# Negated scores, an earlier split of the shared weights, and a new order around the gated layer, the expert units and the shared unit

### What is the reference?

```python
x = x + L0_xattn(layernorm(x), ctx, mask)      # 16 heads over 2048 context rows
x = x + L0_attn(layernorm(x))                  # gated layer:
    # y = sigmoid(q) * cumsum(exp(k) * v) / (cumsum(exp(k)) + 1e-6)
    # u, g = split(y @ w_swiglu.T);  u * silu(g) @ w_out.T
x = x + L0_ffn(layernorm(x))                   # 8 routed experts (top 1) + 1 shared, F = 256
x = x + L1_xattn(layernorm(x), ctx)            # linear branch:
    # y = z + summary;  (y - mean(y)) / sqrt(var(y) + 1e-5) * gamma + beta
x = x + L1_attn(layernorm(x))                  # last attention, 16 heads, 4 key heads, rotary
    # p = softmax(mask(q @ k.T * 128 ** -0.5));  (p @ v) @ out_kernel
x = x + L1_ffn(layernorm(x))                   # 32 routed experts (top 6) + shared, M = 176
    # silu(x @ gate) * (x @ up) @ down, for the shared unit too
```

### What does the change do?

It has six parts. (1) In the last attention the scores are written with the opposite sign, one minimum replaces a maximum and its negation, and the exponential takes a factor of -1. (2) ACT makes the high part of the shared weights (`guSH`) two steps earlier, after the two other gate and up weights, which also come a step earlier; its two halves lie elsewhere. (3) POOL no longer adds the shift of the linear branch (DVE does, behind the residual's statistics), adds the rotary sum of the second batch's keys only after the second unit's normalisation, and splits the shared weights ahead of a norm. (4) DVE runs the first batch's residual, linear branch and normalisation ahead of the units' products. (5) The shared unit of the second batch writes its gate and up products to banks 4 and 5, and PE's program has the next step's gate products before the turn of the shared unit; the router's products of the first batch come behind an output product. (6) In the gated layer two products of the swiglu go between the steps of the second batch's values. One small load also shares another one's semaphore.

```diff
@@ loads @@
-            sp.dma_start(bv[:], a["bv"]).then_inc(in_bv, 16)
+            sp.dma_start(bv[:], a["bv"]).then_inc(in_consts, 16)
...
@@ tiles @@
-        guSH, guSL = (at(n, [P, KD, 2 * SHW], AT_CTX + i * 6 * KB, F32R) for i, n in enumerate(("guSH", "guSL")))
+        guSH, guSL = (at(n, [P, KD, 2 * SHW], AT_CTX + i * 8 * KB, F32R) for i, n in enumerate(("guSH", "guSL")))
+        SHARED6 = ps[4:6]
...
-            def shift(b):
-
-                nc.gpsimd.tensor_tensor(xn[:, b, :], x[:, b, :], rows[:, 2, :], ALU.add).then_inc(shift_ready, 1)
-
             def rope_add(r):
@@ -586,18 +583,18 @@
             norm(8, 20, 1)
-            shift(0)
             norm(9, 22, 1)
...
             norm(11, 21, 1)
-            shift(1)
             norm(12, 23, 1)
...
             norm(13, 25, 1)
-            for r in range(3, POOL_ROPES):
-                rope_add(r)
+            rope_add(3)
+            rope_add(4)
+            pool.wait_ge(norm5, 2)
+            rope_add(rope_at("k", 1))
@@ -617,9 +614,9 @@
             gate_up_low(1, 0, gu1[1], 2 * CW)
-            norm(14, 26, 1)
             pool.wait_ge(guH_ready, 3)
             nc.gpsimd.tensor_tensor(guSL[:], gush[:], guSH[:].bitcast(F32), ALU.subtract).then_inc(guL_ready, 1)
+            norm(14, 26, 1)
             down_low(0, 0, dnsh[:], SHW // P)
@@ -776,7 +773,7 @@
                     context_high(1, m)
-            act.wait_ge(in_bv, 16)
+            act.wait_ge(in_consts, 32)
             half(-1, lambda: weights_high(0), lambda: (context_high(0, 0), context_high(0, 1)))
@@ -901,7 +898,8 @@
                     act.wait_ge(gu6_done, FIRST6[step, b] if fixed else B * step + b + 1)
-                    nc.scalar.activation(sg6[:, b, 0:width], ps[2 * b][:, 0:width], ACT.Silu).then_inc(silu6_done, 1)
+                    gate = SHARED6[0] if fixed and (step, b) == (0, 1) else ps[2 * b]
+                    nc.scalar.activation(sg6[:, b, 0:width], gate[:, 0:width], ACT.Silu).then_inc(silu6_done, 1)
@@ -939,7 +937,7 @@
                         last = nc.scalar.activation(P5[:, u % 2, h, :], P5[:, u % 2, h, :], ACT.Exp,
-                                                    bias=nmax5[:, 1, u * GH + h:u * GH + h + 1],
+                                                    bias=nmax5[:, u * GH + h:u * GH + h + 1], scale=-1.0,
                                                     accum_out=sum5[:, 0, u * GH + h:u * GH + h + 1])
@@ -951,17 +949,18 @@
                     silu6(0, SHW, range(1))
-                if s == B * NKV:
-                    act.wait_ge(in_sh, 32)
-                    nc.scalar.activation(guSH[:], gush[:], ACT.Copy).then_inc(guH_ready, 1)
                 if 0 <= s - 3:
...
+                if s == B * NKV - 4:
+                    split_gate_up(1, 0, 0)
                 if s == B * NKV - 3:
-                    split_gate_up(1, 0, 0)
+                    split_gate_up(2, 1, 0)
                 if s == B * NKV - 2:
-                    split_gate_up(2, 1, 0)
+                    act.wait_ge(in_sh, 32)
+                    act.wait_ge(p5_done, PROJ5.index(("q", 6)) + 1)
+                    nc.scalar.activation(guSH[:], gush[:], ACT.Copy).then_inc(guH_ready, 1)
                 if s == B * NKV + 2:
@@ -1241,19 +1240,21 @@
-            def gated_values(b):
-                dve.wait_ge(cum_done, b + 1)
-                then(nc.vector.scalar_tensor_tensor(out=yden[:, b, :], in0=CO[b][:, D:2 * D], scalar=1e-6,
-                                                    in1=eq[:, b, :], op0=ALU.add, op1=ALU.mult))
-                then(nc.vector.reciprocal(yden[:, b, :], yden[:, b, :]))
-                nc.vector.tensor_tensor(yt[:, b, :], CO[b][:, 0:D], yden[:, b, :], ALU.mult).then_inc(xn_ready, 1)
-
             def swiglu(b, blocks):
...
                                             ALU.mult).then_inc(sw_ready, 1)
+
+            def gated_values(b):
+                dve.wait_ge(cum_done, b + 1)
+                then(nc.vector.scalar_tensor_tensor(out=yden[:, b, :], in0=CO[b][:, D:2 * D], scalar=1e-6,
+                                                    in1=eq[:, b, :], op0=ALU.add, op1=ALU.mult))
+                if b:
+                    swiglu(0, range(FB - 2, FB - 1))
+                then(nc.vector.reciprocal(yden[:, b, :], yden[:, b, :]))
+                nc.vector.tensor_tensor(yt[:, b, :], CO[b][:, 0:D], yden[:, b, :], ALU.mult).then_inc(xn_ready, 1)
@@ -1292,8 +1293,8 @@
             gated_values(1)
+            swiglu(0, range(FB - 1, FB))
             copy_batch(5, 1)
-            swiglu(0, range(6, FB))
@@ -1413,6 +1414,7 @@
                 chain_stats(x, b, 20)
+                nc.vector.tensor_tensor(xn[:, b, :], x[:, b, :], rows[:, 2, :], ALU.add)
@@ -1424,7 +1426,6 @@
                 dve.wait_ge(rstd_ready, 9 + 3 * b)
-                dve.wait_ge(shift_ready, b + 1)
                 then(nc.vector.scalar_tensor_tensor(out=x[:, b, :], in0=hx[:, b, :], scalar=rstd[:, 22 + b:23 + b],
@@ -1459,6 +1460,12 @@
                     route(1)
+                if u == NU0 - 6:
+                    residual(0)
+                if u == NU0 - 5:
+                    linear_branch(0)
+                if u == NU0 - 4:
+                    linear_sum(0)
                 if u == NU0 - 3:
@@ -1466,12 +1473,6 @@
                     down_low0(DOWN_LOWS0[u])
-                if u == NU0 - 6:
-                    residual(0)
-                if u == NU0 - 5:
-                    linear_branch(0)
-                if u == NU0 - 4:
-                    linear_sum(0)
                 if u == NU0 - 2:
@@ -1542,11 +1543,9 @@
                 then(nc.vector.scalar_tensor_tensor(
-                    out=P5[:, u % 2], in0=ps[4][:].rearrange("p (h k) -> p h k", h=GH), scalar=SCALE,
-                    in1=causal.unsqueeze(1).broadcast_to([P, GH, P]), op0=ALU.mult, op1=ALU.add))
-                then(nc.vector.reduce_max(nmax5[:, 0, u * GH:(u + 1) * GH], P5[:, u % 2], AX.X))
-                nc.vector.tensor_scalar(nmax5[:, 1, u * GH:(u + 1) * GH], nmax5[:, 0, u * GH:(u + 1) * GH], -1.0, None,
-                                        ALU.mult).then_inc(soft5, 1)
+                    out=P5[:, u % 2], in0=ps[4][:].rearrange("p (h k) -> p h k", h=GH), scalar=-SCALE,
+                    in1=causal.unsqueeze(1).broadcast_to([P, GH, P]), op0=ALU.mult, op1=ALU.subtract))
+                nc.vector.tensor_reduce(nmax5[:, u * GH:(u + 1) * GH], P5[:, u % 2], AX.X, ALU.min).then_inc(soft5, 1)
@@ -1582,7 +1581,9 @@
                     if e is None:
-                        last = nc.vector.tensor_tensor(h6[:, b, IT * M1 - SHW:IT * M1], ps[2 * b + 1][:, 0:SHW],
+                        if b:
+                            dve.wait_ge(up6_done, 1)
+                        last = nc.vector.tensor_tensor(h6[:, b, IT * M1 - SHW:IT * M1], (SHARED6 if b else ps)[1][:, 0:SHW],
                                                        sg6[:, b, :], ALU.mult)
@@ -1982,7 +1983,7 @@
             spread_reciprocals(n)
-            pe.wait_ge(in_consts, 16)
+            pe.wait_ge(in_consts, 32)
             cumulate(0)
@@ -2022,8 +2023,8 @@
             swiglu(0, 7)
+            swiglu_out(0, 6)
             turn_batch(yt, 5, 1)
-            swiglu_out(0, 6)
             swiglu_out(0, 7)
@@ -2134,23 +2135,33 @@
-            def gate_up6(step, b, par, width):
+            def gate_up6(step, b, par, width, parts=range(2), banks=None):
                 fixed = isinstance(step, int) and step < 2
...
                 elif step:
-                    pe.wait_ge(h6_ready, FIRST6[0, b])
+                    if not b:
+                        pe.wait_ge(h6_ready, FIRST6[0, b])
                 else:
...
                 tokens = slice(b * P, (b + 1) * P)
-                for i in range(2):
+                shared_last = banks is not None
+                banks = banks or ps[2 * b:2 * b + 2]
+                for i in parts:
+                    if shared_last and i:
+                        pe.wait_ge(tanh1_done, 2)
                     part = slice(i * width, (i + 1) * width)
-                    last = product3(ps[2 * b + i][:, 0:width],
+                    last = product3(banks[i][:, 0:width],
                                     [(xH[:, k, tokens], xL[:, k, tokens], high[:, k, part], low[:, k, part])
                                      for k in range(KD)], True, True)
-                last.then_inc(gu6_done, 1)
+                    if i == 0 and shared_last:
+                        last.then_inc(gu6_done, 1)
+                if shared_last:
+                    last.then_inc(up6_done, 1)
+                elif 1 in parts:
+                    last.then_inc(gu6_done, 1)
@@ -2232,9 +2243,6 @@
                     last.then_inc(s5_done, 1)
-                if s == B * NKV + 1:
-                    pe.wait_ge(xT_ready, 10)
-                    logits1(0)
                 if s == B * NKV + 3:
@@ -2248,6 +2256,9 @@
                         last.then_inc(proj_done, 1)
+                if s == B * NKV + 1:
```

(16 more changed lines are left out.)

### Where does the old version spend its time?

How to read it: one execution, slowest core, us unless ns; L and a number is a source line. 1 busy time by engine, 2 the same in 40 slices (tenths; PEclk the granted TensorE clock), 3 DMA queues, 4 the chain that set the end, 5 groups by cost and what they waited for, 6 DMA issues and landing times.

```text
span 643.4 us, 9341 instructions
## 1 busy us (share of the span) xinstructions
PE 616.0 (96%) x3112; PEld 465.2 (72%) x3112; DVE 468.7 (73%) x884; ACT 327.5 (51%) x753; POOL 391.8 (61%) x278
## 2 busy tenths in 40 slices
PE   8998998999999999999999999999989898999997
PEld 6665566668676686766867378878547578999997
DVE  6699888888998889888898955756796855333333
ACT  3655925818257182571823425474345644555552
POOL 2867798798767777577774702291331413877772
PEclk9999999999999999999999999999999979999999
DMA  8800000001000023002310033400380101545400
GB/s 306 314 1 1 0 2 1 1 0 34 2 0 2 2 97 165 0 2 79 155 45 1 0 150 162 194 4 1 118 357 1 46 5 58 203 140 197 150 14 16
DMA packets 12521, 48.62 MB, mean 76 GB/s; under 512 B 1856, under 2 KB 2240, under 8 KB 11200
## 3 DMA queue, kind: packets, MB, share of 16 engines
q1 hardware_dynamic: 12192, 47.58, 19.9%
q10 hardware_dynamic: 288, 0.53, 0.3%
HBM read 47.84 MB, written 0.26 MB: 75 GB/s over the span
## 4 chain that ended last, share of the span: by engine, by line
PE 69%; DVE 12%; POOL 8%; ACT 5%; issue 4%; DMA 1%; SPq 0%; DVEq 0%; POOLq 0%; ACTq 0%
PE ps L1784 11%; PE ps L2061 7%; PE ps L2063 7%; PE ps L2062 7%; POOL psums L510 6%; PE ps L1772 3%; PE ps L1773 3%; PE ps L1771 3%; PE ps L2247 2%; PE ps L1688 2%; PE ps L2054 2%; PE ps L1754 2%; PE ps L1729 2%; PE ps L1728 2%; PE ps L1730 2%
## 5 line engine op out<-in xcount | busy, mean ns | idle before, releaser
L510 POOL TENSOR_TENSOR psums<-psums,S 128x512 f32<-128x512 f32 x108 | 142.6, 1321 | 14.6 <-POOL psums L510 0.4
L1784 PE MATMUL ps<-S,V 128*128 128x512 f32 x256 | 129.0, 592 | 0.3 <-ACT S L717 0.3
L1085 DVE SCALAR_TENSOR_TENSOR S<-ps,krstd,maskT 128x512 f32<-128x512 f32 x128 | 95.5, 748 | 25.1 <-PE ps L1773 21.4
L1771 PE MATMUL ps<-QH,KH 128*128 128x512 f32 x128 | 91.9, 718 | 1.0 <-DVE S L1085 1.0
L1111 DVE TENSOR_TENSOR S<-S,ps 128x512 f32<-128x512 f32 x128 | 79.1, 679 | 9.3 <-PE ps L1797 9.3
L605 POOL TENSOR_TENSOR guL<-gu,guH 128x1408 fp32r<-128x1408 f32 x16 | 51.4, 3214 | 48.6 <-ACT guH L889 48.6
L717 ACT ACTIVATE S<-S 128x512 f32<-128x512 f32 x128 | 73.1, 636 | 7.0 <-DVE S L1111 7.0
L1075 DVE TENSOR_TENSOR ps<-ps,S 128x512 f32<-128x512 f32 x104 | 71.6, 688 | 0.0
L1590 DVE SCALAR_TENSOR_TENSOR h<-ps,comb,sg 128x176 f32<-128x176 f32 x64 | 22.7, 397 | 60.5 <-ACT sg L904 60.4
L494 POOL TENSOR_TENSOR KL<-K,KH 128x512 fp32r<-128x512 f32 x32 | 41.9, 1309 | 28.1 <-ACT K L654 20.6
L1784 PEld LDWEIGHTS ps<-S,V 128*128 128x128 f32 x256 | 46.4, 189 | 14.6 <-issue 5.0
(11 more groups left out here) (278 smaller groups left out, 1634.4 us busy)
## 6 DMA issues: line engine op xcount, KB each, us to landing
gu<-in_gu SPq DMA_DIRECT2D x16, 704.0 KB, 4.2
dn<-in_down SPq DMA_DIRECT2D x12, 384.0 KB, 3.1
ctxF<-in_ctxT SPq DMA_DIRECT2D x8, 512.0 KB, 11.1
wo<-in_wo SPq DMA_DIRECT2D x2, 2048.0 KB, 9.8
w<-in_w SPq DMA_DIRECT2D x1, 2560.0 KB, 8.5
d<-in_d SPq DMA_DIRECT2D x1, 2304.0 KB, 15.0
wq<-in_wq SPq DMA_DIRECT2D x4, 512.0 KB, 12.2
wsw<-in_wsw SPq DMA_DIRECT2D x1, 2048.0 KB, 7.4
```

The costliest lines, as they stand in the source:

```text
L510: nc.gpsimd.tensor_tensor(psums[n % 2][:], S[:, 0, :] if j == 1 else psums[n % 2][:], S[:, j, :], ALU.add).then_inc(psum_step, 1)
L1085: nc.vector.scalar_tensor_tensor(out=S[:, j, :].rearrange("p (h q) -> p h q", h=GH), in0=SC[j % 3][:].rearrange("p (h q) -> p h q", h=GH), ...
L1771: mm(SC[j % 3][:], KH[:, keys], QH[:], start=True, stop=False)
L1784: last = mm(PO[:], V[n // 2 % 2][:, j, n % 2, :], S[:, j, :], start=(j == 0), stop=(j == NT - 1))
```

### How fast was the old version?

| what | us |
|---|---|
| median of 3 runs | 643.76 (643.67 to 644.57) |
| the profiled execution, its span in the trace | 645.22, 643.4 |
| PE busy | 616.0 (96%) |
| DVE busy | 468.7 (73%) |
| POOL busy | 391.8 (61%) |
| ACT busy | 327.5 (51%) |
| chain that ended last | PE 69%, DVE 12%, POOL 8%, ACT 5% |
| granted PE clock, slices of 16 us | 9 tenths or more in all but one, 7 tenths in the slice of 515 to 531 |
| gated layer, second batch, on the chain: cumulated sums on PE, denominators, reciprocal, values, turn | 392.28, 393.17, 393.63, 395.42, 395.90 |
| negation of the maxima (L1548) in the first seven units | 0.17 each |
| normalisation (L1535) in units 2 to 7 | 0.69 each |
| output products (L2247), eight of them, from 523.98 | 1.89 |

### What happened to the run time?

Run time went down by 1.5%.

The changed kernel takes 635.33 us (median of 4 runs, 634.63 to 635.46); the kernel before took 643.71 us in the same comparison (641.76 to 644.57). The ratio is 0.9853, 95% interval 0.9837 to 0.9869: faster by 8.4 us. Executions of one and the same kernel differ by how often PE's clock is halved for a few microseconds, so the mean granted clock of an execution (0.992 to 1.0) is given where it matters. The profiled execution of the changed kernel has a span of 633.6 us at 0.997, against 643.4 us at 0.995.

The account below looks back on a forecast made before the run. Stretches that PE fills alternate with stretches where PE waits for DVE. 5.5 - 0.35 + 1.1 + 1.3 + 0.9 + 0.8 + 0.7 = 9.95 us off 643.76 gives 633.8; with allowance 634.5, range 631 to 639.5.

Parts of the forecast that it names:

- The wait, the idle and the clock: End of the last attention: 2.1 us of PE wait and about 3.5 us of half clock should go, 5.5 us gained.
- The three measures: End of the last attention: negation dropped, split earlier, output products before the router; together they gain 5.5 us.
- The earlier split: Last attention: the split of the shared weights, moved earlier, meets the last rotary sum and costs 0.35 us more.
- Holding back one rotary sum on POOL: Last attention: the normalisation at 477.85 no longer meets POOL's adding (1.78 instead of 0.69 us before), 1.1 us gained.
- The first batch's chain ahead of the units' products: Last attention: the chain moves into DVE's idle before the units' products, some 2 us over three; 1.3 us taken.
- The separate banks of the second batch's shared unit: Second batch's shared unit: PE works through its 1.24 us wait, 0.9 us gained.
- The gated layer's order: Gated layer: the changed order gives about 0.8 us.
- The shift on DVE, the dropped negations and POOL's shorter queue: Shift moved to DVE, negations dropped, POOL's queue shorter: about 0.7 us gained together.
- clock term: End of the last attention: about 3.5 us of PE half clock should not come if PE's idle goes.

### Why was the prediction right?

The forecast was 634.5 us with a range of 631 to 639.5; the time is 635.33. The main cause of the outcome, and its largest single part, is the one it put first. DVE's negation of the row maxima took 2.29 us behind POOL's split of the shared weights (normally 0.17 us), so PE stood idle for 2.46 us, and after that it ran at half clock for more than 6 us. In the two traces this stretch is worth 5.77 us: 2.42 of idle and 3.35 of clock. On the chip, the changed kernel with the split put back to its late place takes 633.78 us, and 639.17 with the negation and the router's old place put back as well: 5.4 us for the wait and what follows it. The other parts weigh about as much together: with the wait put back the changed kernel was still 5.25 us faster than the kernel before (639.17 against 644.42 us), and the traces give these parts 5.0 us (2.13 + 1.10 + 0.90 + 0.60 + 0.28, below).

Point by point:

- The wait, the idle and the clock, forecast at 5.5 us, measured 5.77 us in the profiles (2.42 of idle where 2.1 were forecast, 3.35 of clock where 3.5 were). Right in mechanism. What the forecast did not see is that the half clock is not a fixed price. The kernel before has three of 25 executions at a granted clock of 1.0; they take 641.57 to 641.82 us, and the changed kernel's one at 1.0 takes 634.63. So about 7.0 us of the gain need no clock at all, and the difference of medians, 8.4 us, has only about 1.4 us of it, where 3.5 were forecast. Three of the changed kernel's four executions have a mean clock of 0.997 themselves, in the profiled one by a half clock at 100 to 105 us, in work that the change doesn't touch.
- The three measures were summed up as one cure. They are three cures, each enough by itself: in the kernel before, the negated scores alone took 639.73 us, the earlier split alone 640.26, the router's products behind the output products alone 640.87, against 644.39. The three falls add up to 12.3 us; the whole change, with all its other parts, gives 8.4.
- The earlier split was forecast to cost 0.35 us at the last rotary sum. It cost 0.44 us there (1.95 us instead of 1.51), but two more splits moved with it, and another rotary sum took 1.69 us instead of 0.69; the traces lose 0.56 us in that stretch. With the other two measures in place the move buys nothing: putting the splits back late made the changed kernel faster, 633.75 against 634.63 us at a clock of 1.0. The forecast counted part of the cost and did not ask whether the move was still needed.
- Holding back one rotary sum on POOL: forecast 1.1 us, measured 1.10; the normalisation took 0.69 us instead of 1.78.
- The first batch's chain ahead of the units' products: forecast 1.3 us, measured 2.13 in the traces, and with that part alone put back the kernel took 2.0 to 2.2 us more. This is the term that was sized too small: DVE's idle ahead of three products, 2.06 us together, was taken as a bound and cut down. It was PE's idle that went, 0.31 us ahead of one unit's down products and nearly all of the 1.46 us before the turn of those tokens. PE at that turn before:

```profile
453.92 0.44 PE L1935 MATMUL ps<-consts,xn 128*128 128x128 f32 x2 [1.46 <-DVE xn L1434]
```

And after:

```profile
452.15 0.44 PE L1936 MATMUL ps<-consts,xn 128*128 128x128 f32 x2
```

- The separate banks of the second batch's shared unit: forecast 0.9 us, measured 0.90.
- The gated layer's order: forecast 0.8 us. The traces show 0.97 us at the second batch's first products and 0.37 given back by the router that follows: 0.60. What gives it back is POOL: DVE has the variance for the next normalisation at 399.45 in the changed kernel, but POOL's inverse square root starts at 400.39, when POOL's split of an expert's weights ends; before, that split ended at 399.45 and the variance came after it, at 399.51.
- The shift on DVE, the dropped negations and POOL's shorter queue: forecast 0.7 us; the traces show 0.28, 0.39 and 0.21 us in three stretches of the last attention, 0.88 together.

The sum of the forecast without its clock term is 9.95 - 3.5 = 6.45 us, against about 7.0 at full clock. That the forecast came within 1 us is thus in part luck: the clock was counted 2.1 us too high, and the rest, the chain above all, 0.6 too low.

### What carries over to other kernels?

When an engine's instruction waits behind another engine's, look at what a third that waits for both can do meanwhile: giving PE its other products first was worth 3.5 us alone, where removing the wait was worth 4.1 to 4.7, since in the profile PE's idle cost more after its end (3.35 us of clock) than while it lasted (2.42 us). When several measures aim at one wait, try each alone and then take them away one by one; one of three here, with the other two in place, was only a cost. And a gain that rests on the clock has to be counted by how often the clock falls, over many executions, not from one trace.

### What did the runs show of the hardware?

A DVE instruction of 128x4 elements, 0.17 us by itself, took 2.29 to 2.31 us while POOL subtracted 128x1536 elements, and ended with POOL's instruction. Others ran on unhindered at the same time: the reduction of 128x512 at 511.57 in the kernel before took its usual 0.69 us inside the split, and so did copies out of PSUM. Instructions that add or multiply two SBUF tensors were held (1.95 us instead of 0.69 for a rotary sum). The Trainium skill, page "SBUF — State Buffer", section "SBUF: two separate sides", says that DVE and GpSimd share a pair of ports under an exclusive lock, which one side holds for its whole instruction while the other waits; it names DVE instructions in a two-port mode or with two SBUF inputs. The traces agree: the held instruction ends with the other engine's, or less than its own usual length behind it. The negation has one SBUF input, and no row shows the mode in which it ran.

The half clock follows an idle of PE, but not every one, and not for a fixed time. In all eight profiles PE idles 2.16 to 2.20 us before a turn at 99.5 us, in work that no kernel here changed; from 100 to 105 us the granted clock is 0.66 to 0.73 in four of them and 1.0 in the other four. In the last attention, the clock was down at once when PE resumed in the kernel before, and only after the router's products (0.63 us) in the kernel with the wait put back, where the output products took 2.82 us and not 3.76. The Trainium skill, page "TensorE: Matmul & The Clock Gate", section "What's actually happening", says that a gate sets PE's clock by how busy PE has been and that it has two levels; the windows of about 0.5 and 1.0 agree.
